# Grouped attention: the loop over pairs of batches unrolled, the halves of the maximum folded out of PSUM, and squares and one weighting tile moved around the transposes

**Trace summary.** How to read it: one execution, slowest core, us unless ns; L and a number is a source line. 1 busy time by engine, 2 the same in 40 slices (tenths; PEclk the granted TensorE clock), 3 DMA queues, 4 the chain that set the end, 5 groups by cost and what they waited for, 6 DMA issues and landing times. The chain is left out here.

```text
span 2524.6 us, 60407 instructions
## 1 busy us (share of the span) xinstructions
PE 2219.2 (88%) x24530; PEld 1726.2 (68%) x24530; DVE 1607.9 (64%) x3097; ACT 1189.3 (47%) x2108; POOL 1521.3 (60%) x1333
## 2 busy tenths in 40 slices
PE   5988898999695878699999999999999999978997
PEld 4666677787453555488787887878788788854553
DVE  4898988777444447567676766667666676632434
ACT  4767777676212324355455554544555455520111
POOL 4343344233161412399898898989989889941563
PEclk8999999999797768899999999999999999988999
DMA  6545545544221000100000000000000000011431
GB/s 167 157 118 160 153 126 158 153 112 136 83 79 51 1 1 1 72 26 5 23 26 26 26 26 26 2 26 26 26 26 26 27 2 26 2 34 37 140 123 38
DMA packets 91193, 156.26 MB, mean 62 GB/s; under 512 B 14661, under 2 KB 70690, under 8 KB 90682
## 3 DMA queue, kind: packets, MB, share of 16 engines
q1 hardware_dynamic: 84794, 140.14, 18.0%
q0 software_dynamic: 6144, 12.30, 1.9%
HBM read 89.94 MB, written 25.58 MB: 46 GB/s over the span
## 5 line engine op out<-in xcount | busy, mean ns | idle before, releaser
L2054 DVE SCALAR_TENSOR_TENSOR gc_s<-ps,gc_rk,gc_mask 128x224 f32<-128x224 f32 x768 | 305.5, 446 | 314.4 <-PE ps L1875 310.7
L1796 POOL TENSOR_TENSOR gc_pl<-gc_s 128x896 bf16<-128x896 f32 x192 | 319.3, 1676 | 7.9 <-ACT gc_s L2000 7.9
L408 POOL TENSOR_TENSOR ll_cl<-ll_c,ll_ch 128x1000 bf16<-128x1000 f32 x48 | 107.6, 2242 | 354.4 <-ACT ll_ch L660 354.4
L1989 ACT ACTIVATE x_chan<-ps,cols 128x512 f32<-128x512 f32 (+1 forms) x192 | 130.0, 677 | 366.2 <-PE ps L1841 366.2
L1891 PE MATMUL ps<-gc_vf,gc_s 128*112 128x129 bf16 x1536 | 280.4, 223 | 0.0
L1891 PE MATMUL ps<-gc_vf,gc_pl 128*112 128x129 bf16 x1536 | 279.7, 221 | 0.0
L1891 PE MATMUL ps<-gc_vl,gc_s 128*112 128x128 bf16 x1536 | 279.2, 218 | 0.0
L1853 PE MATMUL ps<-gc_wh,gc_chl 128*128 128x128 bf16 x3072 | 278.0, 219 | 0.2 <-ACT gc_kf L1990 0.2
L1785 POOL TENSOR_TENSOR gc_sql<-x_chan 128x512 bf16<-128x512 f32 (+1 forms) x192 | 195.4, 1018 | 134.1 <-ACT x_chan L1989 134.1
L1875 PE MATMUL ps<-qbuf,gc_kf 128*128 (+1 forms) x1536 | 248.6, 263 | 21.9 <-issue 21.5
L2000 ACT ACTIVATE gc_s<-gc_s 128x896 f32<-128x896 f32 x192 | 183.0, 953 | 176.5 <-DVE gc_s L2091 173.6
(11 more groups left out here) (253 smaller groups left out, 6088.3 us busy)
## 6 DMA issues: line engine op xcount, KB each, us to landing
ll_c<-in_ctx_t SPq DMA_DIRECT2D x48, 500.0 KB, 6.4
ll_kk<-ll_kh SPq DMA_DIRECT2D x384, 62.5 KB, 2.4
gc_chl<-ctx_split SPq DMA_DIRECT2D x32, 750.0 KB, 5.7
ll_kk<-ll_kl POOLq DMA_DIRECT2D x192, 62.5 KB, 2.3
ctx_split<-ll_ch SPq DMA_DIRECT2D x48, 250.0 KB, 6.1
ctx_split<-ll_cl SPq DMA_DIRECT2D x48, 250.0 KB, 6.3
e_wtb<-e_rows SPq DMA_DIRECT2D x24, 448.0 KB, 5.2
e_w<-in_w1b SPq DMA_DIRECT2D x8, 736.0 KB, 4.3
```

Of the source, the lines that this page charges most:

```text
L1796: pool.tensor_tensor(pl[:, h, lo:hi, :], s[:, h, lo:hi, :], high_of(h, lo, hi, 0, QN), ALU.subtract).then_inc(p_ready, 1)
L2054: m = v.scalar_tensor_tensor(s[:, k % 2, t, :].rearrange("p (a q) -> p a q", q=S), ps[:, SC_BANK[j % 2], o:o + QN].rearrange("p (a q) -> p ...
```

**Starting point.**

| | before |
|---|---|
| median of 3 runs | 2526.55 us (2522.6 to 2531.28) |
| profiled execution, its own time | 2526.36 us |
| its span | 2524.6 us, mean granted clock 0.947 |
| PE busy | 2219.2 us (88%) |
| DVE busy | 1607.9 us (64%) |
| ACT busy | 1189.3 us (47%) |
| POOL busy | 1521.3 us (60%) |
| the stage's matmuls of scores (L1875) | from 1076.9 to 2232.7 us |

**Task.**

```python
q = (hidden_states @ Wq + bq).reshape(b, s, NH, HD).transpose(0, 2, 1, 3)
k = (encoder_hidden_states @ Wk + bk).reshape(b, se, NKV, HD).transpose(0, 2, 1, 3)
v = (encoder_hidden_states @ Wv + bv).reshape(b, se, NKV, HD).transpose(0, 2, 1, 3)
k = jnp.repeat(k, GROUPS, axis=1)
v = jnp.repeat(v, GROUPS, axis=1)
q = _rmsnorm(q, qn_w)
k = _rmsnorm(k, kn_w)
scores = jnp.einsum('bhsd,bhed->bhse', q, k) * scale + attention_mask[:, None, :, :]
probs = jax.nn.softmax(scores, axis=-1)
out = jnp.einsum('bhse,bhed->bhsd', probs, v)
```

**Change tried.** The loop over pairs of batches becomes straight code on every engine. The running maximum of the last pair of tiles is written to PSUM like those before, and one reduction out of PSUM folds its two halves into `m1`, where before the last pair went to an SBUF tile `m2` and a second operation folded `m2`. On VectorE the fifth running maximum comes ahead of the last scaling. On TensorE two of three groups of squares come ahead of `maxima`, and between `maxima` and `spread` stand the third group and the first tile of the last four of the weighting.

```diff
@@ -1686,7 +1686,6 @@
         sql = env.sb(ctx, "gc_sql", [P, NP], BF16)
         one16 = env.sb(ctx, "gc_one16", [P, 1], BF16)
         sq = env.x_chan[:, :, :].rearrange("p k n -> p (k n)")[:, 0:NP]
-        m2 = env.z[:, 0:2, :].rearrange("p t d -> p (t d)")[:, 0:2 * QN]
         sqh = sq.bitcast(BF16).rearrange("p (n w) -> p n w", w=2)[:, :, 1]
         m1 = env.z[:, 2, :][:, 0:QN]
         w32 = s[:, 0, :, :].rearrange("p t q -> p (t q)")[:, 0:2 * KD * GKV * GD].rearrange("p (n k e) -> p n k e", n=2, k=KD)
@@ -1708,7 +1707,6 @@
         v_ps, v_hi, v_ready = sem("v_ps"), sem("v_hi"), sem("v_ready")
         s_ps, s_used = sem("s_ps"), sem("s_used")
         run_first, run_own = sem("run_first"), sem("run_own")
-        m2_own = sem("m2_own")
         mx_ready, mt_ps, mt_ready, mb_ps = sem("mx_ready"), sem("mt_ps"), sem("mt_ready"), sem("mb_ps")
         d_ready, e_ready, p_ready = sem("d_ready"), sem("e_ready"), sem("p_ready")
         pv_ps, ro_ready, o_ready = sem("pv_ps"), sem("ro_ready"), sem("o_ready")
@@ -1726,9 +1724,8 @@
                 for n in range(2 * GKV):
                     step(unit(n), unit(n + 1), unit(n + 2))
 
-            with eng.Fori(0, B // 2 - 1) as two:
-                batches(2 * two, False)
-            batches(B - 2, True)
+            for two in range(B // 2):
+                batches(2 * two, two == B // 2 - 1)
 
         def number(unit):
             return unit[0] * GKV + unit[1]
@@ -1759,7 +1756,7 @@
             load(1, 1)
             sp.dma_start(mask[:, :, :], dram["mask_t"]).then_inc(m_loaded, 16)
             sp.dma_start(valid[:, :], dram["valid"]).then_inc(m_loaded, 16)
-            with sp.Fori(0, B // 2 - 1) as two:
+            for two in range(B // 2 - 1):
                 for x in range(2):
                     sp.wait_ge(v_ps, (2 * two + x + 1) * GKV * NG)
                     load(2 * two + 2 + x, x)
@@ -1876,13 +1873,14 @@
                                       qbuf[:, b + 1, p2, k * QN:(k + 1) * QN], start=(n == 0), stop=(n == 2))
                 m.then_inc(s_ps, 1)
 
-            def weigh(w, n):
+            def weigh(w, n, t0=0, t1=CT):
                 k, u = w[1], number(w)
                 if n == 0:
                     pe.wait_ge(v_ready, (u + 1) * NG)
                     pe.wait_ge(o_ready, u + 1)
-                pe.wait_ge(p_ready, u * CH + n + 1)
-                for t in range(n * CT, (n + 1) * CT):
+                if t0 == 0:
+                    pe.wait_ge(p_ready, u * CH + n + 1)
+                for t in range(n * CT + t0, n * CT + t1):
                     for f in range(2):
                         at, to = f * HQ, (f + 1) * HQ
                         hi, lo = high_of(k % 2, t, t + 1, at, to)[:, 0, :], pl[:, k % 2, t, at:to]
@@ -1890,13 +1888,13 @@
                         for i, (part, val) in enumerate(((hi, values_hi), (hi, values_lo), (lo, values_hi))):
                             m = pe.matmul(ps[0:HQ, PV_BANK, f * 130:f * 130 + val.shape[-1]], part, val,
                                           start=(t == 0 and f == 0 and i == 0), stop=(t == NTT - 1), skip_group_check=True)
-                if n == CH - 1:
+                if n == CH - 1 and t1 == CT:
                     m.then_inc(pv_ps, 1)
 
             def maxima(unit):
                 u = number(unit)
                 pe.wait_ge(mx_ready, u + 2)
-                if not (isinstance(u, int) and u == 0):
+                if u:
                     pe.wait_ge(d_ready, u * CH)
                 for j in range(2):
                     m = pe.transpose(ps[0:HQ, MAX_BANK, j * P:(j + 1) * P], m1[:, j * HQ:(j + 1) * HQ], env.ident[:, :])
@@ -1943,20 +1941,22 @@
                 if p:
                     keys(p, 2)
                     values(p, 0)
-                if s_:
-                    maxima(s_)
-                if p:
                     if w:
                         pe.wait_ge(ot_ready, number(w) + 1)
                     if s_:
                         pe.wait_ge(var_ready, number(p))
                     squares(p, 0)
                     squares(p, 1)
+                if s_:
+                    maxima(s_)
+                if p:
                     squares(p, 2)
+                if w:
+                    weigh(w, 2, 0, 1)
                 if s_:
                     spread(s_)
                 if w:
-                    weigh(w, 2)
+                    weigh(w, 2, 1, CT)
                 if p:
                     values(p, 1)
                     values(p, 2)
@@ -2036,7 +2036,7 @@
         def _(v):
             v.sem_inc(s_used, 2)
             v.sem_inc(mx_ready, 1)
-            RUNS = NPR - 2
+            RUNS = NPR - 1
             v.wait_ge(m_loaded, 32)
 
             def variance(p):
@@ -2066,17 +2066,14 @@
                     v.wait_ge(run_own, u * RUNS + j - 1)
                 pair = s[:, k % 2, 2 * j:2 * j + 2, :].rearrange("p t q -> p (t q)")
                 run = ps[:, RUN_BANK, 0:2 * QN]
-                if j < NPR - 1:
-                    v.tensor_tensor(run, pair, run, ALU.max).then_inc(run_own, 1)
-                else:
-                    v.tensor_tensor(m2, pair, run, ALU.max).then_inc(m2_own, 1)
+                v.tensor_tensor(run, pair, run, ALU.max).then_inc(run_own, 1)
 
             def single(unit):
                 u = number(unit)
-                v.wait_ge(m2_own, u + 1)
-                if not (isinstance(u, int) and u == 0):
+                v.wait_ge(run_own, (u + 1) * RUNS)
+                if u:
                     v.wait_ge(mt_ps, u)
-                v.tensor_tensor(m1, m2[:, 0:QN], m2[:, QN:2 * QN], ALU.max).then_inc(mx_ready, 1)
+                v.tensor_reduce(m1, ps[:, RUN_BANK, 0:2 * QN].rearrange("p (a q) -> p q a", a=2), AX.X, ALU.max).then_inc(mx_ready, 1)
 
             def peaks(unit):
 
@@ -2101,8 +2098,8 @@
                     running(s_, 2)
                     scaled(s_, 4)
                     running(s_, 3)
+                    running(s_, 4)
                     scaled(s_, 5)
-                    running(s_, 4)
                     running(s_, 5)
                     single(s_)
                     peaks(s_)
```

**Predicted.** The prediction took TensorE to set the pace of the changed stage. From 2526.5 us it took 40 for the loop and 51 for the maximum, giving 2435, and said 2440 us for some returned waiting; range 2422 to 2480.

**Outcome.** Run time went down by 2.9%.

The kernel after takes 2453.81 us (median of 4 runs, 2448.84 to 2454.64) against 2526.42 us before: a ratio of 0.9707 with a 95% interval of 0.9686 to 0.9729, so 73 us or 2.9% faster. The forecast was 2440 us, in a range of 2422 to 2480.

What follows compares the result with a forecast made beforehand.

Steps and rivals of the forecast that it cites:

- TensorE is the bound: In the stage changed, TensorE sets the pace: busy 77.14 of the 80 us behind the loop, GpSimd 73.80 us.
- GpSimd's share would still fit into the shorter unit: GpSimd idles 1.55 us per unit, so its work still fits a shorter unit, with 0.7 us to spare.
- The rival of a lower clock for a fuller TensorE: Fuller PE gets a lower clock, or straight code starves it: over 1.5 us per unit, 2540 us; chance of slower 0.03.
- The loop: Loop over batch pairs: edges cost 5.8 us each; straight code removes seven, saving about 40 us.
- 13,000 more matmuls of straight code: In the slower-kernel rival, the amount of added straight code on PE that might starve it; 2540 us, slower 0.03.
- No fetch stall in straight code: The last eight units, already straight code, show no "issue" wait, so no new fetch stall was expected.
- The wait for the maximum: PE's wait for `z` before the transposes, 47.7 us in 64 units, ends because `m1` comes about 1 us earlier.
- PE comes 0.4 us later, having sixteen squares to do first: On PE before the transposes, sixteen short squares matmuls come first, delaying PE 0.4 us and helping end its wait.
- what would wait next: Some saving returns as a short wait for row maxima or the third squares' low half: 2435 becomes 2440 us.
- the saving forecast for the maximum and the order together: PE's wait before the transposes, with the pipeline's refill: 0.8 us in each of 64 units, 51 us saved.

**Why the prediction was nearly right, and where its steps missed.**

The main cause of the outcome: TensorE sets the pace of this stage, and the change took away its two kinds of idle time. Straight code removed six jumps of TensorE (35 us of the stage). VectorE's change, the maximum folded out of PSUM and one step of it moved into a wait, removed TensorE's wait for the maximum in each unit (57 us beside straight code). The third part, TensorE's new order, then cost 15 us. Sum in the stage: 35 + 57 - 15 = 77 us; 4 us came back behind it; the time fell from 2526.4 to 2453.8 us. The forecast was 2440, in a range of 2422 to 2480, so it is 14 us off. Part of its nearness is luck, as two errors partly cancel: the end of the wait for the maximum was worth 57 us and not 51, and TensorE's new order, taken as harmless, cost 15.

**TensorE is the bound: right.** It was busy for 77.14 of 80 us in units without a jump before, and in the kernel after it reads as busy for all of 600 us out of the middle of the stage, at the full granted clock. That GpSimd's share would still fit into the shorter unit, with 0.7 us to spare, was right too: it waits 1.0 us in each (58.5 us in 59 units). The rival of a lower clock for a fuller TensorE didn't come true.

**The loop: right in kind, its count off by one.** The prediction took 5.8 us per edge from the spacing of the units and multiplied by seven, 40 us. A loop of seven passes jumps back six times; leaving it costs nothing of that kind. The same seven stands in the prediction's 13,000 more matmuls of straight code; it is six times 1,824, some 10,900. The trace before had said so: TensorE has six waits for "issue" (for nothing that the profile shows) at the jumps, 21.5 us together. With straight code alone the kernel took 2490.4 us, and the stage was 35.2 us shorter, 5.9 us per jump. Each such edge of the loop is 3.3 to 3.8 us of such a wait, and then a stretch of lower granted clock, in the edge at 1380 us some 3 us at 0.50 to 0.71. There the first twelve matmuls of scores and six of the keys take 1383.58 to 1387.48, 3.90 us, where the same work takes 2.45 us at full clock (2137.34 to 2139.79). The edge belongs to TensorE: with the loop put back on it alone the kernel took 2487.5 us and the stage was 36.1 us longer, with the loop put back on VectorE, ScalarE and GpSimd alone 2448.6 us and the stage was the same. The Trainium skill, page "Advanced Engine Details and Errata", section "ISA Cache", gives TensorE 128 KB of instruction cache and 256 instructions to 16 KB. By that figure the loop's body on TensorE, 8 x 228 matmuls and as many weight loads, would be an estimated 228 KB and could not stay in the cache over a jump, while the others' 315, 189 and 142 instructions (VectorE, ScalarE, GpSimd in one pass of the trace) would fit into their 32 KB. The runs with the loop on one side or the other agree with it, but none varied the length of the body.

**No fetch stall in straight code: right.** The unit of the kernel with straight code alone is as long as before, 17.75 us, and TensorE's waits in the stage have no "issue" row.

**The wait for the maximum: right in mechanism, its shift about right.** The prediction said that `m1` would come about 1 us earlier, by a reduction of 0.62 us in place of an operation of 1.13 us and by a running maximum moved into a wait of 0.66 us, and that the wait would end. It did: the reduction takes 0.624 us, with TensorE's order of before `m1` comes 1.04 us earlier against the last matmul of the values, and of TensorE's wait of 47.7 us 3.6 us are left, at two units only. No run parts the reduction from the moved maximum; by the rows, 0.44 to 0.51 us are the shorter operation and the rest is the move. Why the old operation took 1.13 us the prediction did not ask, and the trace before tells: it ran beside an operation of GpSimd (`gc_sql`), which had started 0.09 to 0.17 us ahead of it, in 62 of 64 units. In the last unit, with GpSimd idle, the same operation takes 0.39 us, less than the reduction; in the first, where it started 0.09 us ahead of `gc_sql`'s end, 0.39 us as well. In the kernel after, the reduction starts some 0.4 us ahead of `gc_sql`, with GpSimd idle. So the moved maximum alone, with the old operation, might have done as well: by these rows an operation of 0.39 us would just have been through before `gc_sql`. That is an estimate; it was not tried.

**"PE comes 0.4 us later, having sixteen squares to do first": true but not needed.** The prediction took the reordering as a harmless part of the gain and forecast 0.8 us per unit for both together. The gap before the transposes was 0.88 us, and the shift of 1.04 us alone covers it: with straight code and the fold, and TensorE's order of before, the kernel took 2433.6 us, 20 us less than the kernel after (beside a kernel before of 2525.1 us where the kernel after had one of 2526.4), and its stage was 15.0 us shorter, 0.24 us per unit. With the order and without the fold it was 2479.3 us. The order is worth 12 us where the maximum is late and costs 15 us where it isn't.

**The step that failed: what would wait next.** The prediction named the row maxima and the third squares as places where some time could return. Neither shows as a wait in the middle of the stage. What returned is a wait at the end of another chain: spread (TensorE), differences (VectorE), two exponentials and behind them `gc_orow`, the scaled output of the unit before (ScalarE), and the turn of that output, its transposes on TensorE. TensorE's new order puts the first of four weighting tiles ahead of the spread, so the spread stands 4.08 us ahead of the turn (1615.61 to 1619.69) where it stood 4.32 us ahead (2132.82 to 2137.14), and `gc_orow` needs 4.03 us from the spread in both kernels (1615.61 to 1619.64 and 2132.82 to 2136.85). TensorE waits about 0.12 us (the turn starts 0.17 us behind the matmul ahead of it, where 0.05 us is the spacing without a wait) and starts up again 0.05 us slower. The waits of the profile don't list it, because the modelled end of that matmul covers the gap. With `gc_orow` one exponential earlier and nothing else changed, the kernel took 2438.9 us: 10.1 us of the stage's 15 came back. The other 5 us are put down to the mixed order itself, by the timeline alone: from the end of the values' first group to the end of the weighting TensorE issues for 2.63 us after and 2.56 us with the order of before. In its size, the saving forecast for the maximum and the order together was 51 us, and 42 us came (77.3 - 35.2).

**Behind the stage** 4 us are lost that the prediction left out. From the last `gc_mt` to the output projection's first matmul it is 23.0 us after and 21.2 us before, and the granted clock in the 14 us behind that `gc_mt` is 0.69 after and 0.88 before. That is half of it at most: with straight code and the fold the clock there is 0.87 and the distance 21.2 us, and yet the part behind the stage is 291.6 us, against 288.5 before and 289.2 with straight code alone. The cause of these 4 us stays open.

**What to carry to other kernels.**

When an engine waits for a result of another, first see whether the producer can be moved by the length of the gap; here it could, and reordering the waiting engine's own work only shifted its other deadlines. When an operation of the producer looks slow for its size, compare its duration where the other engines are idle before replacing it. Every operation that is moved across a handover changes the lead of each chain that starts there, so list the chains that start and end at the moved point with their slack in the trace: here 0.29 us of slack before the turn was shorter than the tile of 0.35 us that was put ahead of the spread. Here the loop was paid on the engine that sets the pace, once per jump back and not per pass; the engines with idle time at the jump could keep theirs.

**What the runs showed of the hardware.**

- A jump back of TensorE over a body of 8 x 228 matmuls costs 5.9 us on average here: 3.3 to 3.8 us until the first matmul, and most of the rest by the lower granted clock behind it. The Trainium skill, page "Advanced Engine Details and Errata", section "Control Flow Timing", gives about 51 ns for a branch and 108 ns for a compare-and-branch. Nothing of that size could be read here; what was measured is the whole way to the next matmul, and it decides.
- A maximum over the two halves of 448 f32 columns in PSUM, read with a stride by a reduction, takes 0.624 us, also in the first unit of the kernel after, where it runs wholly beside an operation of GpSimd. The elementwise maximum of 224 columns with both inputs in SBUF takes 0.39 us where GpSimd is idle and 1.06 to 1.13 us where it starts behind an operation of GpSimd: it then ends 0.24 us behind that operation's end. GpSimd's next operation, `gc_kl`, is longer too, 1.13 us where it takes 0.98 us in the kernel after. A maximum of 448 columns with one input in PSUM takes 0.620 to 0.622 us in all 64 units, with GpSimd busy or idle. This is read from the times alone, by a difference between units; no run varied it. The rows, of the kernel before, are of a unit in the middle and of the last one (VectorE's second row, GpSimd idle since 2231.53):

```profile
2130.59 0.98 POOL L1785 TENSOR_TENSOR gc_sql<-x_chan 128x476 bf16<-128x476 f32 x1 [1.56 <-ACT x_chan L1989]
2130.76 1.06 DVE L2079 TENSOR_TENSOR z<-z 128x224 f32<-128x224 f32 x1
2131.53 1.13 POOL L1802 TENSOR_TENSOR gc_kl<-gc_kf 128x476 bf16<-128x476 f32 x1
...
2230.50 1.03 POOL L1807 TENSOR_TENSOR gc_vl<-gc_vf 128x512 bf16<-128x512 f32 x1
2235.22 0.39 DVE L2079 TENSOR_TENSOR z<-z 128x224 f32<-128x224 f32 x1
```

- The Trainium skill, page "VectorE: DVE Perf Modes", section "Rules for kernel authors", calls `tensor_reduce` the slowest VectorE operation. Here it took 0.624 us against 0.39 us of the `tensor_tensor` that it replaced, where that ran with GpSimd idle; beside GpSimd the `tensor_tensor` was the slower one.
- A matmul of one column costs TensorE's issue 0.026 us: the squares' 24 matmuls pass in 0.6 us, so they are a poor filler for a gap of 0.9 us.
